# Two alternating buffers for the normed values, and an earlier place for the rounded pair's transposes, in the last stage of a gated two-layer network

### Which function is being tuned?

```python
def bitlinear158(x, w, b):
    xq = act_quant(rms_norm(x))          # rounded to -128..127 by the row's largest value
    wq = weight_quant(w)                 # -1, 0, 1
    return jnp.einsum('bsd,od->bso', xq, wq) + b
...
h = jax.nn.silu(bitlinear158(x, w1, b1))         # 512 -> 2048
h = jax.nn.gelu(h, approximate=False)
h = layer_norm(h, ln_g, ln_b)
return bitlinear158(h, w2, b2)                   # 2048 -> 512
...
x = x + jnp.tanh(g_ffn[1]) * _L1_ffn_ref(_layernorm(x, axis=-1), ...)
```

### What does the change do?

`y` becomes a list of two buffers, taken by the parity of the pair, and each step is told that parity. `shift` of pair b waits only for the transposes of pair b-2. Both `q2_transpose` steps move ahead in the order: the first tile's before the `h` step of the next pair's first tile, the second tile's before its second `h`. `deq2` becomes a step of its own in the same place. The loop holds two rounds instead of one, runs twice, and one more round stands behind it.

```diff
-    y = sb("f_y", [P, 2, INNER])
+    y = [sb(f"f_y{i}", [P, 2, INNER]) for i in range(2)]
...
-        order = [("h", 1, 0), ("mm1", 1, 1), ("q2_transpose", -1, 0), ("stats", 0, 0), ("h", 1, 1), ("q2_transpose", -1, 1),
+        order = [("q2_transpose", -1, 0), ("h", 1, 0), ("stats", 0, 0), ("mm1", 1, 1), ("q2_transpose", -1, 1), ("h", 1, 1),
                  ("mm2", -1, 0), ("shift", 0, 0), ("add", -1, 0), ("mm2", -1, 1), ("gelu", 1, 0), ("quantize_x", 2, 0),
                  ("xq", 2, 0), ("add", -1, 1), ("x_transpose", 2, 0), ("deq1", 2, 0), ("mm1", 2, 0),
-                 ("affine", 0, 0), ("quantize", 0, 0)]
+                 ("affine", 0, 0), ("quantize", 0, 0), ("deq2", 0, 0)]
...
-        with eng.Fori(0, PAIRS - 3) as i:
-            full_round(i + 1)
-        for r in range(PAIRS - 2, PAIRS + 1):
-            full_round(r)
+            full_round(r, r % 2)
+        with eng.Fori(0, PAIRS // 2 - 2) as i:
+            full_round(i * 2 + 1, 1)
+            full_round(i * 2 + 2, 0)
+        for r in range(PAIRS - 3, PAIRS + 1):
+            full_round(r, r % 2)
...
-                    dve.wait_ge(s["q2T_full"], b * 2)
+                    if not (isinstance(b, int) and b == 0):
+                        dve.wait_ge(s["q2T_full"], b * 2 - 2)
                     for i in range(2):
-                        nc.vector.scalar_tensor_tensor(out=y[:, i, :], in0=z[:, i, :], scalar=mv2[:, i, 0:1], in1=ln_g[:, :],
+                        nc.vector.scalar_tensor_tensor(out=y[par][:, i, :], in0=z[:, i, :], scalar=mv2[:, i, 0:1], in1=ln_g[:, :],
...
-
+                if what == "deq2":
                     dve.wait_ge(s["added"], b * 2)
                     nc.vector.tensor_scalar(deq2[:, :], a2[:, :], w_deq[:, 1:2], None, ALU.mult).then_inc(s["q_scale2_done"], 1)
```

More of the change, by code:

```diff
@@ L1815, in rounds, with full_round @@
     def rounds(eng, step):
-        order = [("h", 1, 0), ("mm1", 1, 1), ("q2_transpose", -1, 0), ("stats", 0, 0), ("h", 1, 1), ("q2_transpose", -1, 1),
+        order = [("q2_transpose", -1, 0), ("h", 1, 0), ("stats", 0, 0), ("mm1", 1, 1), ("q2_transpose", -1, 1), ("h", 1, 1),
                  ("mm2", -1, 0), ("shift", 0, 0), ("add", -1, 0), ("mm2", -1, 1), ("gelu", 1, 0), ("quantize_x", 2, 0),
                  ("xq", 2, 0), ("add", -1, 1), ("x_transpose", 2, 0), ("deq1", 2, 0), ("mm1", 2, 0),
-                 ("affine", 0, 0), ("quantize", 0, 0)]
-        def full_round(r):
+                 ("affine", 0, 0), ("quantize", 0, 0), ("deq2", 0, 0)]
+        def full_round(r, par):
             for what, ahead, t in order:
                 if not isinstance(r, int) or 0 <= r + ahead < PAIRS:
-                    step(what, r + ahead, t)
+                    step(what, r + ahead, t, (par + ahead) % 2)
         for r in range(-2, 1):
-            full_round(r)
-        with eng.Fori(0, PAIRS - 3) as i:
-            full_round(i + 1)
-        for r in range(PAIRS - 2, PAIRS + 1):
-            full_round(r)
+            full_round(r, r % 2)
[4 more added lines that the diff above has]
+            full_round(r, r % 2)
     with nc.Block() as block:
@@ L1845, in _, with step @@
                          kept.w_d[half:].rearrange("c p n -> p c n")).then_inc(s["w2_loaded"], 16)
-            def step(what, b, t):
+            def step(what, b, t, par):
                 if what == "add" and t == 1:
@@ L1969, in step @@
                         dve.wait_ge(s["shifted"], b * 2 + i + 1)
-                        nc.vector.scalar_tensor_tensor(out=y[:, i, :], in0=y[:, i, :], scalar=rstd2[:, i:i + 1], in1=ln_b[:, :],
+                        nc.vector.scalar_tensor_tensor(out=y[par][:, i, :], in0=y[par][:, i, :], scalar=rstd2[:, i:i + 1], in1=ln_b[:, :],
                                                        op0=ALU.mult, op1=ALU.add).then_inc(s["affine_done"], 1)
@@ L1974, in step @@
                         dve.wait_ge(s["affine_done"], b * 2 + i + 1)
-                        nc.vector.tensor_reduce(amax2[:, i:i + 1], y[:, i, :], AX.X, ALU.max, apply_absolute_value=True
+                        nc.vector.tensor_reduce(amax2[:, i:i + 1], y[par][:, i, :], AX.X, ALU.max, apply_absolute_value=True
                                                 ).then_inc(s["small2"], 1)
@@ L2027, in step @@
                         act.wait_ge(s["squared"], b * 2 + i)
-                        nc.scalar.activation(junk[:, :], y[:, i, :], ACT.Square, accum_out=sum_sq[:, i:i + 1]
+                        nc.scalar.activation(junk[:, :], y[par][:, i, :], ACT.Square, accum_out=sum_sq[:, i:i + 1]
                                              ).then_inc(s["squared"], 1)
@@ L2032, in step @@
                     for i in range(2):
-                        nc.scalar.activation(y[:, i, :], y[:, i, :], ACT.Identity, bias=magic[:, :],
+                        nc.scalar.activation(y[par][:, i, :], y[par][:, i, :], ACT.Identity, bias=magic[:, :],
                                              scale=q_scale2[:, i:i + 1]).then_inc(s["rounded2"], 1)
@@ L2085, in step @@
                     for k in range(IT):
-                        op = nc.tensor.transpose(q2T_psum[:, k, :], halves(y[:, t, k * P:k * P + P]), identh[:, :])
+                        op = nc.tensor.transpose(q2T_psum[:, k, :], halves(y[par][:, t, k * P:k * P + P]), identh[:, :])
                     op.then_inc(s["q2T_full"], 1)
```

### Where does the old version spend its time?

The page is one execution under the profiler, slowest core; times in us unless marked ns, Lnnn a source line. Parts: engine busy times, 40 slices in busy tenths (PEclk is TensorE's granted clock), DMA queues, the critical chain, the costliest instruction groups (busy, mean ns, idle before and its releaser), DMA issues. The chain is left out here.

```text
span 1929.4 us, 25927 instructions
## 1 busy us (share of the span) xinstructions
PE 1528.5 (79%) x9692; PEld 891.9 (46%) x9692; DVE 957.7 (50%) x1636; ACT 772.6 (40%) x997; POOL 256.0 (13%) x274
## 2 busy tenths in 40 slices
PE   3589888886559999977989999999999745565545
PEld 3444444442548888864435445354453322222222
DVE  2555556552534444424554564555645164666653
ACT  1144444444123443322244344343433346555553
POOL 0000002000042232012112011021110010010000
PEclk8699999998669999998899999999999977878877
DMA  6333333331243464223000010010100110000000
GB/s 189 70 68 72 75 75 71 62 70 58 99 159 136 168 212 152 107 76 141 21 25 28 8 36 12 24 35 1 35 2 1 65 73 0 11 11 22 11 11 22
DMA packets 43627, 121.29 MB, mean 63 GB/s; under 512 B 6881, under 2 KB 11793, under 8 KB 39697
## 3 DMA queue, kind: packets, MB, share of 16 engines
q1 hardware_dynamic: 36098, 100.63, 17.4%
q0 software_dynamic: 5760, 18.88, 3.1%
q10 hardware_dynamic: 1680, 0.49, 0.1%
HBM read 80.24 MB, written 23.07 MB: 54 GB/s over the span
## 5 line engine op out<-in xcount | busy, mean ns | idle before, releaser
L510 DVE TENSOR_REDUCE w_neg_max<-ps 128x2 f32<-128x512 f32 x256 | 173.4, 688 | 117.5 <-PE ps L702 115.5
L610 ACT ACTIVATE w_probs<-ps 128x512 f32<-128x512 f32 (+1 forms) x256 | 131.8, 543 | 149.5 <-PE ps L722 149.5
L990 DVE TENSOR_REDUCE c_neg_max<-ps 128x4 f32<-128x1024 f32 x128 | 155.4, 1223 | 57.8 <-PE ps L1124 57.1
L1062 ACT ACTIVATE c_probs<-ps 128x1024 f32<-128x1024 f32 x128 | 125.0, 1033 | 44.9 <-PE ps L1142 44.8
L2072 PE MATMUL ps<-f_w,f_xqT 128*128 128x512 bf16 x256 | 80.3, 484 | 59.7 <-ACT f_h L2016 59.7
L2092 PE MATMUL ps<-f_w,f_q2T 128*128 128x512 bf16 x256 | 79.6, 481 | 39.9 <-DVE x L1946 39.9
L698 PE MATMUL ps<-w_kT,w_qT 99*64 99x256 bf16 x1024 | 106.4, 289 | 5.7 <-DVE w_neg_max L510 4.4
L1124 PE MATMUL ps<-c_kT,c_qT 48*128 48x256 f32 x512 | 66.1, 349 | 53.8 <-DVE c_neg_max L990 38.1
L702 PE MATMUL ps<-w_mask_q,identb 128*128 128x512 bf16 x256 | 101.4, 396 | 0.0
L719 PE MATMUL ps<-w_qT,w_kT 102*128 102x512 bf16 (+1 forms) x256 | 90.9, 358 | 9.1 <-DVE w_neg_max L510 5.0
L1124 PEld LDWEIGHTS ps<-c_kT,c_qT 48*128 48x128 f32 x512 | 43.5, 210 | 110.1 <-DVE c_neg_max L990 47.7
(11 more groups left out here) (294 smaller groups left out, 3130.9 us busy)
## 6 DMA issues: line engine op xcount, KB each, us to landing
m_wgu<-in_m_wgu SPq DMA_DIRECT2D x8, 1408.0 KB, 6.1
y_d<-m_y SPq DMA_DIRECT2D x8, 1280.0 KB, 6.2
c_qT<-c_q_hi SPq DMA_DIRECT2D x64, 128.0 KB, 4.4
c_w_raw<-in_f_w SPq DMA_DIRECT2D x8, 1024.0 KB, 6.8
m_w_raw<-in_f_w SPq DMA_DIRECT2D x8, 1024.0 KB, 6.1
m_wd<-in_m_wd SPq DMA_DIRECT2D x8, 768.0 KB, 6.8
c_ctxT<-in_ctxT SPq DMA_DIRECT2D x8, 512.0 KB, 3.5
c_qT<-c_q_lo SPq DMA_DIRECT2D x32, 128.0 KB, 4.8
```

The lines of the kernel that those rows point to most:

```text
L510: nc.vector.tensor_reduce(neg_max[:, t, h:h + 2], bank(*j).rearrange("p (h k) -> p h k", h=2), AX.X, ALU.max, negate=True).then_inc(done[j ...
L610: nc.scalar.activation(weights(n), src, ACT.Exp).then_inc(done[jobs.slot(j)], 1)
L990: nc.vector.tensor_reduce(neg_max[:, t, :, 2 * ip:2 * ip + 2, gi], banks(*j).rearrange("p r (i k) -> p r i k", i=2), AX.X, ALU.max, negate ...
L1062: nc.scalar.activation(probs[:, n % RING, :, :], banks(*j), ACT.Exp).then_inc(done[jobs.slot(j)], 1)
```

### What were the times without the change?

| what | value |
|---|---|
| median of three runs | 1933.14 us (1930.05 to 1934.07) |
| the profiled execution, own time | 1931.24 us |
| its span in the profile | 1929.4 us |
| mean granted TensorE clock | 0.898 of full speed |
| busy: PE, DVE, ACT, POOL | 79%, 50%, 40%, 13% of the span |

### Faster or slower?

The kernel now needs 2.5% less time.

| what | before | after |
|---|---|---|
| median | 1933.61 us (4 runs, 1930.05 to 1934.13) | 1883.84 us (4 runs, 1880.77 to 1886.29) |
| ratio, 95% interval | | 0.9746 (0.9726 to 0.9765) |
| the profiled execution, own time and span | 1931.24, 1929.4 us | 1886.29, 1884.5 us |
| start of rounding, first to last | 1614.69 to 1906.98 us | 1616.45 to 1863.11 us |

What follows compares the result with a forecast made beforehand. A chain through four engines was taken to bound the last stage; six rounds at about 5.5 us (33 us) plus 2.6 us for the seventh give 36 us, 1933 to 1897 us. Range: 27 to 45 us gained.

Steps and rivals of the forecast that it cites:

- Shift and affine leave the chain: Last stage, steady round: shift and affine, 4.61 us each, run right behind the statistics, under the next pair's first-layer products.
- The copy moved ahead of Silu adds about 2 us to the chain: Last stage, ScalarE: the first tile's 1.97 us copy of transposed values now precedes Silu, for which PE waits.
- The new chain of 22.2 to 23.9 us to the second tile's last-layer products: Steady round, start of rounding to those products: 22.2 to 23.9 us, before 28.7; a round gains 4.8 to 6.5 us.
- The lower bound: Chain of 22.2 us: first tile's last-layer products take 3.6 us, PE keeping its granted clock; expected in most rounds.
- The rest of a round keeps its length: Last stage: the part of a round outside the new chain stays as long, so a round gains 4.8 to 6.5 us.
- the size of the gain per round: Last stage: six rounds gain about 5.5 us each, 33 us; the seventh an estimated 2.6 us; sum 36 us.
- the outermost case: Whole kernel: 45 us gained if every last-layer product runs at the full clock and the last rounds gain more.

### Why the gain was larger than predicted

**The cause.** A round here goes from one start of rounding (ScalarE's quantize step) to the next; the chain is the sequence of steps in it of which each waits for the one before; first-layer products are those with w1, last-layer products those with w2. In a round of the last stage VectorE had to wait with the norm's shift for the second tile's transposes, as both used one buffer; shift and affine (9.2 us) and the add queued behind them then held TensorE's next products. With the second buffer shift and affine run earlier, while Silu and the first-layer products are done, and hold nothing up. The kernel with the buffer alone, in the old order, took 1898.5 us (29.6 us gained); with the order alone 1922.3 us (10.2 us gained); the new loop alone 1931.6 us (nothing). The whole change gained 49.1 us, where 36 had been predicted and 45 at the most.

**Shift and affine leave the chain: right.** The idle time before the shift went from 80.8 us to zero.

**The copy moved ahead of Silu adds about 2 us to the chain: right.** The first-layer products of the second tile start 9.27 us behind the start of rounding instead of 7.41.

**The new chain of 22.2 to 23.9 us to the second tile's last-layer products: a little long.** It measured 21.70 us in the third round and 21.7 to 22.1 in the first six. The lower bound counted the full clock in the first tile's last-layer products, and that held in all six rounds that have first-layer products in front (3.62 us each). TensorE now comes to them from the transposes without a gap.

**The rest of a round keeps its length: nearly.** It grew from 15.42 to 15.85 us, as the small transposes of the next pair, which come behind 2.78 us of idle time, now run at 0.50: 1.31 us for the eight of x where it was 1.11 from first to last, and 0.59 us for the two of the scales where it was 0.38.

**The failed step is the size of the gain per round: six rounds of about 5.5 us, 33 us, and a seventh of an estimated 2.6 us.** The prediction took a middle between the two clocks, although it expected the full one in most rounds, applied the steady figure to the sixth round as well, and got 36 us. Measured: 6.4 us in the five steady rounds, 32.0 us; 9.2 us in the sixth; 4.45 us in the seventh; 45.6 us in all. Of the 10 us that the sum lacks against the traces, 4.5 lie in the steady rounds, which kept the full clock in both groups of last-layer products every time, 3.7 in the sixth and 1.9 in the seventh. In these last two rounds no new pair is quantized between the two adds, so the second tile's products lie on the chain themselves. Before the change they began behind 6.54 and 4.57 us of idle time at the low clock and took 5.64 and 5.30 us; after it, 3.61 us. The sixth round's stretch of before, and its counterpart after:

```profile
1863.90:1867.90 4.00, 4.00 (x10) 1.43 (x11) 0.00 (x0) 1.54 (x2) 0.00 (x0) 0.50 0.00 0
...
1826.50:1830.10 3.60, 3.59 (x16) 1.47 (x16) 0.00 (x0) 3.59 (x3) 0.00 (x0) 1.00 0.00 0
```

So the sixth round gained 7.2 us up to the start of these products and 2.0 us in them. The seventh gained 2.8 us up to their start, close to the estimate of 2.6, and 1.7 us in them, a term that the prediction's sum left at nothing. The prediction read one steady round and carried it over to the sixth. Its 45 us, given as the outermost case, was what the traces then showed; the timed gain of 49.1 us lies beyond even that, and the runs do not show where the last 3.5 us come from.

**Why the two halves give more together.** Their gains alone in the traces sum to 40.0 us, the change has 45.6. With the order alone the first tile's last-layer products have the full clock, but they end under shift and affine, and it is worth nothing. With the buffer alone they are on the chain, but a gap of 2.15 us between the transposes stands in front, and in five of six rounds the clock fell as they began (0.68 in the mean of the third round's; 5.0 to 5.3 us). Only both put them on the chain at the full clock. Putting a gap of 2.1 us in front of them in the changed kernel lost 24.5 us by the timed ratios and 19.7 us in the rounds of the traces: the gap itself, and 1.7 us of clock in four of six rounds. That kernel's seven rounds took 266.4 us, no less than the 262.0 of the buffer in the old order. So what the new order adds to the buffer is the closed gap with the clock that it keeps. That this is also the whole of the 5.6 us is argued from these rounds and was not tested by itself.

That TensorE falls back to half its clock in a long wait between two groups of products, and starts the next group slow, is also what the Trainium skill states in "TensorE: Matmul & The Clock Gate", under "HAM oscillation — how this bites in real kernels". The trace agrees: 0.50 in the first-layer products behind 6.05 us of idle time, 1.00 in the last-layer products right behind them. The waits in the Trainium skill's own case are longer than the gap of 2.1 to 2.2 us that cost the clock here in most rounds.

**What stays open.** The rounds account for 45.6 us and the timed ratio for 49.1 (45.4 to 53.0). The profiled execution of the changed kernel was the longest of its four (1886.29 us) and that of before lay under its median, so most of the difference may be the spread between executions; the loop's form, whose timing allows up to 3.9 us, is not excluded by timing either, though its rounds in the trace are as long as before. Where it lies was not traced. The start of rounding in the first round alone moved between 1608.6 and 1617.4 us over these kernels.

### What carries over to other kernels?

When a step is taken off the chain, write the chain down once more for the rounds at each end of the pipeline: other steps are missing there, and work that had slack in a steady round decides the time. And count the clock only where TensorE's work is on the new chain: closing a gap in front of it can be worth more than the gap (here 2.1 us, and 1.7 us of clock in most rounds), but little while another engine still ends later. A buffer and an order that each look like half of a change should be tried together before either is judged.

### What did the hardware show that had not been expected?

The power on GpSimd behind the statistics, two values in each partition, took 0.70 us before and takes 2.73 to 2.77 us in all seven rounds now, where it runs beside the shift. In the third round it ended 0.6 us behind the first of the two shift instructions (2.3 us each, two operands from SBUF), having started 0.14 us behind its start. It cost nothing here, as its result is needed only after both shifts. With the second buffer alone it took as long (2.73 to 2.77 us); with the order alone, where the shift starts later, 0.69 to 0.70 us. The Trainium skill, "SBUF — State Buffer", section "Who interferes with whom", says that a VectorE instruction with two SBUF inputs contends with a GpSimd instruction that reads SBUF; these numbers agree.

An idle time of 2.1 us with sixteen small transposes before it had two outcomes on the same program: the next sixteen products took 3.63 us in two rounds and 5.31 us in four. Which of them comes goes with the first-layer products ahead of the gap. Before the change, with the new loop alone, with the buffer alone and with the gap put into the changed kernel, 24 rounds in all have such a gap of 2.1 to 2.2 us. In the nine whose sixteen first-layer products had taken 6.06 us or more, so had run slow for longer, the clock held (3.62 or 3.63 us); in the fifteen with 5.97 us or less it fell (5.0 to 5.3 us). With no gap, in the changed kernel and with the new order alone, it held in all twelve rounds, after first-layer products of 5.01 to 6.26 us.
